# Second attention: band probabilities stored and reloaded skewed from GpSimd's DMA queue

## The diff under test

The stores of band probabilities and the loads of REL leave SP's sequence and are issued by GpSimd, in an order of their own: in each period first the four loads of the unit being worked on, then the four stores of the next. GpSimd has no other work in this stage after the setup. On SP the two first bias loads move behind the second bias store, and a bias load waits in addition for the store of the probabilities that were in its buffer two units before.

```diff
                 if u >= 2:
                     sp.wait_ge(st_ready, 2 * (last_band[u - 2] + 1))
+                    sp.wait_ge(p_stored[g % 4], 16 * ((g - 8) // 4 + 1))
...
-            def store_probs(u, t):
-                g = 4 * u + t
-                sp.wait_ge(pb_done, 4 * (g + 1))
...
-            def load_rel(u, t):
-                g = 4 * u + t
-                sp.wait_ge(p_stored[g % 4], 16 * (g // 4 + 1))
...
             for p in range(-2, NU):
-                if p >= 0:
-                    for t in range(4):
-                        load_rel(p, t)
                 if -1 <= p < NU - 3:
                     load_queries(p + 3)
...
-                if probs:
-                    store_probs(p + 1, 0)
                 if bias:
                     store_bias(p + 2, 0)
-                if probs:
-                    store_probs(p + 1, 1)
-                if bias:
+                    store_bias(p + 2, 1)
                     load_bias(p + 2, 0)
-                    store_bias(p + 2, 1)
-                if probs:
-                    store_probs(p + 1, 2)
-                if bias:
                     load_bias(p + 2, 1)
                 if probs:
                     store_rows(p + 1)
-                    store_probs(p + 1, 3)
...
+            def store_probs(u, t):
+                g = 4 * u + t
+                pool.wait_ge(pb_done, 4 * (g + 1))
+                if slot_before[g] is not None:
+                    h = slot_before[g]
+                    pool.wait_ge(p_loaded[h % 4], 16 * (h // 4 + 1))
+                pool.dma_start(PS[ps_slot[g], :, :, band_cols(u, t)], BD[g % 8][:, :, band_cols(u, t)]).then_inc(p_stored[g % 4], 16)
+
+            def load_rel(u, t):
+                g = 4 * u + t
+                pool.wait_ge(p_stored[g % 4], 16 * (g // 4 + 1))
+                if u:
+                    pool.wait_ge(st_ready, 2 * (last_step[u - 1] + 1))
+                skew = bass.AP(tensor=PS.tensor, offset=ps_slot[g] * P * QUAD * BAND + 1,
+                               ap=[[QUAD * BAND + 1, P], [BAND, QUAD], [1, MAXPOS]])
+                pool.dma_start(REL[g % 4][:, :, :], skew).then_inc(p_loaded[g % 4], 16)
+
             for done in finished:
                 pool.sem_clear(done)
+            pool.wait_ge(pads, 16 * (2 * RS_SLOTS + 3))
+            for p in range(-1, NU):
+                for t in range(4):
+                    if p >= 0:
+                        load_rel(p, t)
+                for t in range(4):
+                    if p + 1 < NU:
+                        store_probs(p + 1, t)
```

## What the kernel has to compute

```python
rel = jnp.tril(idx[:, None] - idx[None, :])
rk = embk[rel]
rv = embv[rel]
att = jnp.einsum('bhtd,bhsd->bhts', q, k) * scale + jnp.einsum('bhtd,tsd->bhts', q, rk)
att = jnp.where(causal[None, None], att, -jnp.inf)
att = jax.nn.softmax(att, axis=-1)
y = jnp.einsum('bhts,bhsd->bhtd', att, v) + jnp.einsum('bhts,tsd->bhtd', att, rv)
```

## Baseline

| | before |
|---|---|
| time, median of 3 runs | 3522.8 us |
| profiled execution | 3520.98 us |
| its span | 3519.1 us |
| PE (TensorE matmul) busy | 3122.7 us (89%) |
| DVE (VectorE) busy | 2617.3 us (74%) |
| ACT (ScalarE) busy | 2327.0 us (66%) |
| POOL (GpSimd) busy | 262.5 us (7%) |
| DMA queue q1, share of 16 engines' span | 40.2% |
| transposes of REL on PE (L908) | x1024, 135.3 us busy, 4.0 us idle before them, for REL's DMA |
| stores PS<-f_BD of 768 KB, issued by SP | x112, 5.5 us to landing |
| loads f_REL<-PS of 512 KB, issued by SP | x128, 8.8 us to landing |

### Profiler output for the unedited kernel

The page is one execution under the profiler, slowest core; times in us unless marked ns, Lnnn a source line. Parts: engine busy times, 40 slices in busy tenths (PEclk is TensorE's granted clock), DMA queues, the critical chain, the costliest instruction groups (busy, mean ns, idle before and its releaser), DMA issues. The chain is left out here.

```text
span 3519.1 us, 54981 instructions
## 1 busy us (share of the span) xinstructions
PE 3122.7 (89%) x19126; PEld 1280.2 (36%) x19282; DVE 2617.3 (74%) x5086; ACT 2327.0 (66%) x4211; POOL 262.5 (7%) x725
## 2 busy tenths in 40 slices
PE   9669999999999999997993898989989898989776
PEld 6412222222222222225771444444444444444422
DVE  7678888888888888854773768696869686866423
ACT  3237777777777777784551576767676767677544
POOL 0220000000000000004651000000000000000021
PEclk9769999999999999999996899999999999999989
DMA  5520101010101010000337979797979788885101
GB/s 182 168 69 10 40 11 41 11 41 11 40 10 40 10 40 10 6 1 7 103 120 220 307 239 296 252 313 241 301 239 306 245 278 270 272 277 181 51 12 48
DMA packets 339861, 468.06 MB, mean 133 GB/s; under 512 B 28208, under 2 KB 315024, under 8 KB 336528
## 3 DMA queue, kind: packets, MB, share of 16 engines
q1 hardware_dynamic: 339024, 463.10, 40.2%
q10 hardware_dynamic: 576, 1.57, 0.2%
HBM read 249.31 MB, written 214.70 MB: 132 GB/s over the span
## 5 line engine op out<-in xcount | busy, mean ns | idle before, releaser
L571 DVE TENSOR_REDUCE b_MX<-b_pS 128x2 f32<-128x1024 f32 x1024 | 1207.4, 1220 | 178.8 <-PE b_pS L462 174.4
L554 ACT ACTIVATE b_PT<-b_pST 128x512 f32<-128x512 f32 x2048 | 1058.6, 602 | 284.8 <-PE b_pST L490 284.8
L490 PE MATMUL b_pST<-b_QS,b_KS 98*128 98x512 bf16 (+1 forms) x1900 | 580.1, 386 | 7.4 <-ACT b_PT L554 7.3
L502 PE MATMUL b_pO<-b_PT,b_V 128*32 128x512 f32 x4096 | 546.6, 606 | 16.2 <-ACT b_PT L554 16.1
L1000 DVE TENSOR_REDUCE f_MX<-f_pS 128x1 f32<-128x512 f32 (+3 forms) x896 | 472.6, 583 | 98.0 <-PE f_pS L870 95.9
L963 ACT ACTIVATE f_PT<-f_pST 128x768 f32<-128x768 f32 (+3 forms) x480 | 340.3, 718 | 304.2 <-PE f_pST L908 301.2
L966 ACT ACTIVATE f_PT<-f_pST 128x1024 f32<-128x1024 f32 (+2 forms) x448 | 371.0, 865 | 82.9 <-PE f_pST L896 81.4
L490 PEld LDWEIGHTS b_pST<-b_QS,b_KS 98*128 98x128 bf16 (+1 forms) x2048 | 157.3, 97 | 639.1 <-ACT b_PT L554 517.9
L462 PE MATMUL b_pS<-b_KS,b_QS 64*128 64x512 bf16 x2048 | 336.4, 395 | 56.1 <-DVE b_MX L571 20.9
L1006 DVE CUSTOM_DVE_ANT_0 f_BD<-f_pS,f_BD 128x384 f32<-128x384 f32 (+2 forms) x512 | 256.3, 529 | 144.7 <-PE f_pS L876 123.5
L870 PE MATMUL f_pS<-f_KS,f_QS 96*128 96x512 bf16 (+3 forms) x896 | 279.6, 354 | 56.5 <-DVE f_RB L996 28.6
(11 more groups left out here) (192 smaller groups left out, 2910.5 us busy)
## 6 DMA issues: line engine op xcount, KB each, us to landing
f_BD<-RS SPq DMA_DIRECT2D x128, 768.0 KB, 5.2
PS<-f_BD SPq DMA_DIRECT2D x112, 768.0 KB, 5.5
RS<-f_RB SPq DMA_DIRECT2D x128, 512.0 KB, 6.1
f_REL<-PS SPq DMA_DIRECT2D x128, 512.0 KB, 8.8
QKS<-a_PARTS SPq DMA_DIRECT2D x32, 384.0 KB, 4.4
b_QS<-QKS SPq DMA_DIRECT2D x384, 32.0 KB, 2.0
QKS<-m_PARTS SPq DMA_DIRECT2D x32, 384.0 KB, 4.4
f_QS<-QKS SPq DMA_DIRECT2D x192, 64.0 KB, 5.4
```

What stands on the lines that cost most here:

```text
L490: nc.tensor.matmul(bank[:, :], KS[u // UNITS % 2][rows, h, j * P:(j + 1) * P], QS[u % 4][rows, h, :], start=True, stop=True).then_inc(st_r ...
L502: ins = nc.tensor.matmul(pO[DP * h:DP * (h + 1), :], V[pair % 2][:, j, DP * h:DP * (h + 1)], PT[s % PTS][:, h, :], start=(j == 0), stop=(j ...
L554: nc.scalar.activation(PT[s % PTS][:, h, :], pST[n % ST_BANKS][:, :], ACT.Exp).then_inc(st_taken, 1)
L571: nc.vector.tensor_reduce(part, pS[n % S_TILES][:, :, :], AX_X, ALU.max).then_inc(item_taken, 1)
```

## Forecast, written ahead of the run

TensorE was taken to set the stage's pace, busy 271.5 of 300 us in its middle. The sum was 3522.8 - 4 (earlier REL loads) + 4 (slower landings), about 3523 us, with a range of 3505 to 3590.

## Measured

Run time stayed within half a per cent, down by 0.27%.

| | before | after |
|---|---|---|
| time, median of 15 runs | 3521.1 us | 3513.0 us |
| profiled execution | 3520.98 us | 3507.86 us |
| its span | 3519.1 us | 3506.0 us |
| PE busy | 3122.7 us | 3145.6 us |
| POOL busy | 262.5 us | 430.4 us |

The changed kernel is faster: the ratio of the mean times is 0.9973, with a 95% interval of 0.9965 to 0.9981, which is 9.5 us of 3521 (6.7 to 12.3); the medians differ by 8.1 us. One of the fifteen executions after took 6202.56 us, for a reason that no trace shows, and the ratio leaves it out. PE's busy time is not smaller, but more of its matmuls are recorded after (19282 against 19126), so the two sums don't compare.

A forecast was written before the change was run, and what follows sets the result against it.

The forecast's parts named there:

- The step that failed: Whole stage: a faster or freer queue helps only where an engine waits for a moved transfer; engines idled 8.4 us for REL.
- The 8.4 us: First unit: engines idled 8.4 us for REL, 7 times; sooner loads were to give back about half.
- The first unit's gain by GpSimd: First unit: sooner REL loads save 4 us, slower landings beside the busy bias queue may cost 4 us.
- The middle of the stage: Units after the first: no change, as about 2.4 us of slack covers REL loads ending about 1 us later.
- The way to a slower kernel: Eight 6-step units: GpSimd issues of some 5 us cost each about 8 us, total about 3590; slower had chance 0.38.

## Looking back

### Why the prediction was wrong

The forecast was no change, near 3523 us; the kernel became 9.5 us faster (0.9973, 0.9965 to 0.9981). The main cause lies not in the move to GpSimd but in a side effect of the diff: on SP, the first two bias stores of a period now stand ahead of the first two bias loads, instead of store, load, store, load. With that order alone and every transfer on SP, the kernel took 3512.8 us (0.9977, 0.9968 to 0.9986), against 3513.0 us for the whole change; with the transfers on GpSimd and the old bias order it took 3551.5 us. That 3513 lies within the range that was given, 3505 to 3590 us, is owed to its width: no term of the sum led there.

"First unit" below is the stretch from VectorE's first copy to RB to the output copy of the first of the 32 units, read from one execution of each kernel.

- The step that failed: "a faster or freer queue shortens the kernel only where an engine waits for a transfer that is moved", and so the only gain counted was the 8.4 us idle for REL in the first unit. The transfers that moved were not the ones that mattered. In the first unit VectorE waited 17.0 us for the bias loads, five times, more than any engine waited for REL; the diff states their new order, and the sum put it at nothing without a reason. A bias load may leave only when its store has landed, and SP waits for that: with both stores first, the two landings overlap. With the order alone VectorE's wait fell to 9.6 us, and the first unit from 77.52 to 69.75 us; with the transfers on GpSimd the order takes the same wait from 23.2 to 15.1 us. Behind the first unit no such wait is left in the kernel before: the 17.0 us are all that VectorE waits for the bias in the stage.
- The 8.4 us themselves were misread. They are two sides of the one TensorE, 4.0 us of its matmuls in four waits and 4.4 us of its weight loads in three, which overlap; TensorE idled about half as long as the sum took it.
- The first unit's gain by GpSimd, forecast as 4 us less for earlier loads and 4 us more for slower landings: the sum was near by luck, as neither term was right. REL's loads landed no slower (8.6 us against 8.8), and the whole wait for REL vanished. But SP then waited 12.4 us for bias stores that it had issued beside GpSimd's loads, and VectorE 5.5 us for a bias load behind them. GpSimd alone, with the old bias order, shortened the first unit by 1.7 us; added to the new order it shortened it by 1.9 (69.75 to 67.84). In the first unit order and queue add up: 7.8 + 1.7 is 9.5, and the change measured 9.7. In the kernel's time they don't: the order is worth 8.6 us with everything on SP and 38.5 us with GpSimd (3551.5 to 3513.0), and no gain of the queue shows (3512.8 against 3513.0).
- The middle of the stage, forecast not to move: right. From the second unit's output copy to the last one it took 1257.81 us before and 1256.64 after, and with GpSimd taking over only from the third unit on, the kernel took 3524.7 us (1.0006, 0.9996 to 1.0015), though in its profiled execution the unit of the handover alone was 7.3 us longer. The Trainium skill says, in DMA: Bandwidth & Descriptors, section "Issuing engines are not separate DMA queues", that starting transfers from several engines saves only the sequencer's issue time, as all run on the same 16 DMA engines. With the new bias order this case agrees: the second queue changed 3512.8 us into 3513.0. With the old order it made the kernel 30 us slower, as the next point tells.
- The way to a slower kernel, forecast as GpSimd's issue taking some 5 us: it takes 0.76 us for a load and 0.56 us for a store. A slower kernel was near all the same, by another way: GpSimd's loads with the old bias order made it 3551.5 us (1.0089, 1.0072 to 1.0105), as TensorE waited 25.3 us, in five units, for 4 KB rows of maxima that SP issues. In one of these units GpSimd's loads had left 4.75 us ahead of the rows, which took 9.3 us to land, against 4.1 and 6.0 us in the kernel before; that the loads held the rows up is read from this, and no run tried it by itself. In the change the new order has those rows out earlier (in the same unit 6.5 us ahead of the output copy that opens it, instead of 2.4 us behind it), and no engine waits for them. The size that the forecast gave to its own way does not follow from its rows either: four issues of 5 us end 16.6 us later than SP's four, which took 3.43 us, not 14.

Part of the gain is TensorE's clock. Cut the first unit in three, at ScalarE's first copy to PT (the transposed probabilities) and at the first transposes of REL: in the second and third stretch the granted clock was 0.72 and 0.75 before and 0.88 and 0.90 after, between the levels of 1.2 GHz (0.50) and 2.4 GHz (1.00), and PE's busy time there was 32.6 us before and 27.7 after for the same work. In the first stretch, at a clock of 0.50 in both kernels, PE idled 18.2 us before and 15.1 after; in the second it idled 6.0 and 7.8 us, in the third 4.7 and 1.2. So the higher clock of the second stretch did not come with less idle time in it, but behind less of it in the first. No run takes the clock's part by itself.

### What to carry to other kernels

When a diff moves transfers to another queue, list what it does to the order of those that stay: here the new order of two stores and two loads, without the second queue, gave the time of the whole change (3512.8 us against 3513.0). Where an engine's queue waits for a store to land before it issues the load that reads it back, issue all the stores that are ready first, so that their landings overlap. A second queue lets its transfers leave ahead of those that stood in front of them: look which small, urgent transfer is among these. Under the old order the move cost 30 us here, with TensorE waiting for such rows, though that the loads ahead slowed them is not tested by itself.

### What the runs showed of the hardware

GpSimd's issues were cheap, and those of the loads even: 748 to 787 ns for a load of 512 KB, over 116 loads, in a stage where VectorE is busy for 220 of 300 us. A store took 531 to 909 ns, 555 in the median. The Trainium skill, page SBUF — State Buffer, section "SBUF: two separate sides", warns that some VectorE operations lock GpSimd out of the port through which it writes its descriptors; the spread of 39 ns over the loads shows nothing of it with this kernel's VectorE operations, and what made the longest stores take 0.35 us more than the median is not shown.

GpSimd's queue moved its 161.5 MB in 36352 packets, 4.4 KB each. The packets of the whole kernel fell from 339861 to 284053 for the same 468 MB. In 1280 us of the stage (1990 to 3270) the DMA engines were 80% busy before, 79% with the bias order alone and 77% after, at 263, 261 and 261 GB/s. That the larger packets of the second queue take less of the engines' time would fit this, but no run separates it. It bought nothing here: with the bias order fixed, the kernel took 3512.8 us without the second queue and 3513.0 with it.
